# The end of the first scan: one queue stores, a second queue loads, and the last two steps are copied inside the chip

## The chip, the cores and the metric

One core of one Trainium2 chip runs the kernel. The figure is the device time of one execution in microseconds (us); for the kernel before it is 720.22 us, the median of 3 runs (719.98 to 722.74).

## The reference, cut to what matters

`x` has 128 sequences (B) of 64 steps (T) with 256 features (D). Four layers follow one another, each added to its own input:

```python
x = x + rnn(x)        # h = tanh(h @ Wh + x_t @ Wx + b), h0 = cond: a scan over the 64 steps
x = x + mod(x)        # E = x.reshape(b, in_f, img_size): the 64*256 numbers of one sequence read anew
                      # as 256 rows of 64; w = weight * y, normalised over the rows;
                      # einsum('boi,bil->bol', w, E), and the result read back as 64 steps of 256
x = x + gru(x)        # a scan with three gates, and a projection of the state every fourth step
x = x + gated(x)      # a second gated scan
```

The second layer mixes all steps of a sequence, because its contraction index runs over the 256 rows into which the whole sequence is cut, four rows to each step. It therefore needs the first scan's output of every step before it can finish one product.

## The kernel before, in words

All of `x` is held in SBUF as `X`: 128 partitions (half of the features), 64 steps, 2 halves `c`, 128 sequences. `out_x`, `x1_rows` and `l1_rows` are in DRAM. In the profile `x1_rows` reads `x_rows`, and `l1_rows` reads `l_rows`.

**First scan.** Step t of the scan goes TensorE (PE), ScalarE (ACT, tanh into `hT`, L425), PE. VectorE (DVE) adds `hT` to `X` at L582 and raises `x1_ready`, once for each step. A step takes 1.79 us.

**From columns to rows.** The second layer needs `E`: 128 partitions, 2 halves, 8192 numbers, where each partition is one of the 256 rows. A row of `E` is 64 partitions of one (t, c) of `X`, so the data goes through DRAM. SyncE (SP) does all of it on its one queue, in program order. For each group of 4 steps it waits for `x1_ready`, then stores the group with two DMAs of 256 KB, one for each `c` (`store_x1`, L249). Then it waits until the group before has landed in DRAM and loads its 16 rows into `E` with two DMAs of 8 rows (`load_e`, L258). The last group, steps 60 to 63, is stored step by step (64 KB twice, semaphores `last_stored`), and each step is loaded as 4 rows of 32 KB (`load_e_step`, L266). The semaphore `e_first` counts the loads of groups 0 to 7 into `E[:, 0]`, and `e_second` those of groups 8 to 15 into `E[:, 1]`.

**Second layer.** GpSimd (POOL) multiplies `E[:, 0]` by `y` in 16 pieces of 512 columns while the scan still runs. DVE does so with `E[:, 1]` at L587, after a wait for all of `e_second`. On PE a product takes two parts: `modulate(n, 0)` reads `E[:, 0]` and `modulate(n, 1)` reads `E[:, 1]`. There are 32 products and 8 PSUM banks: PE does part 0 of products 0 to 7 first, then part 1 of these eight, and then both parts of one product after the other. The profile shows each part as two matmuls of 128x512. DVE evacuates each product with the gain (L597), SP stores it to `l1_rows` and later loads it back by steps (`L1T`).

**Before the third layer.** When the scan is over, ACT multiplies `X` in place by a power of two, 4 steps at a time (L448), each group when its stores have landed. POOL adds `L1T` to `X` (L364), and the two remaining scans then run interleaved to the end. Their first matmuls read `x_hi`.

```python
for g in range(last):
    store_x1(GROUP * g, GROUP, x1_stored[g % 4])
    if g >= 1:
        if g == 9:
            sp.wait_ge(w_lo_ready, CHUNKS)
        wait_stored(g - 1)
        load_e(g - 1, e_first if g <= 8 else e_second)
```

Of the kernel before, what the change touches and what calls it, by code (L numbers as in the profile page):

```python
# [12 lines left out]
B = 128  # L13
D = 256
KC = D // P
T = 64
# [7 lines left out]
GROUP = 4  # L24
# [2 lines left out]
SLOTS = 8  # L27
MODS = 4
W_HIGH_AT = 24
E_SECOND = 32 * 7 + 16 * GROUP  # L30
B_BANKS = (6, 7, 2, 3, 4, 5, 0, 1) * 3 + (7, 0, 1, 2, 6, 5, 3, 4)
LATE = 2 * NG - 2
C_AT = 2
# [2 lines left out]
def build_kernel(nc, a, out):  # L36
# [6 lines left out]
    with ctx:  # L43
# [3 lines left out]
        def sem(name):  # L47
            return ctx.enter_context(nc.semaphore(name))

        X = sb("X", [P, T, KC, B])  # L50
# [79 lines left out]
        rnn_h = [sem(f"rnn_h{f}") for f in range(KC)]  # L130
        x1_ready = sem("x1_ready")
        x1_stored = [sem(f"x1_stored{i}") for i in range(4)]
        last_stored = [sem(f"last_stored{i}") for i in range(GROUP)]
        e_first = sem("e_first")
        e_second = sem("e_second")
        xmax_ready = sem("xmax_ready")
# [91 lines left out]
        def flat(tile):  # L228
            return tile.rearrange("p c b -> p (c b)")

        block = ctx.enter_context(nc.Block())

        @block.sync
        def _(sp):
            for i, (first, end) in enumerate(X_CHUNKS):
                if i == 1:
                    sp.dma_start(small[:, :], a["small"]).then_inc(small_loaded, 16)
                if i == 5:
                    half = Z0 + 6
                    sp.dma_start(W[:, 0:half * CW], a["w"][:, 0:half * CW]).then_inc(w_loaded[0], 16)  # L240
                    sp.dma_start(W[:, half * CW:], a["w"][:, half * CW:]).then_inc(w_loaded[1], 16)
                sp.dma_start(X[:, first:end, :, :], a["x"][:, first:end, :, :]).then_inc(x_loaded[i], 16)

            x1_t = x1_rows.rearrange("(t c h) (l b) -> (h l) t c b", c=KC, h=2, b=B)

            def store_x1(first, count, done):
                sp.wait_ge(x1_ready, first + count)
                for c in range(KC):
                    sp.dma_start(x1_t[:, first:first + count, c, :], X[:, first:first + count, c, :]  # L249
                                 ).then_inc(done, 16)  # L250

            def wait_stored(g):
                sp.wait_ge(x1_stored[g % 4], 32 * (g // 4 + 1))

            def load_e(g, landed):
                for j in range(2):
                    at = 64 * j + 32 * (g // 4 % 2) + g % 4
                    sp.dma_start(E[at:at + 29:4, g // 8, :], x1_rows[16 * g + 8 * j:16 * g + 8 * j + 8, :]  # L258
                                 ).then_inc(landed, 16)

            last = T // GROUP - 1
            def load_e_step(j):
                t = GROUP * last + j
                at = 64 * (j // 2) + 32 + 16 * (j % 2) + 3
                sp.wait_ge(last_stored[j], 32)
                sp.dma_start(E[at:at + 13:4, 1, :], x1_rows[4 * t:4 * t + 4, :]).then_inc(e_second, 16)  # L266

            for g in range(last):
                store_x1(GROUP * g, GROUP, x1_stored[g % 4])
                if g >= 1:  # L270
                    if g == 9:
                        sp.wait_ge(w_lo_ready, CHUNKS)
                    wait_stored(g - 1)
                    load_e(g - 1, e_first if g <= 8 else e_second)
            store_x1(GROUP * last, 1, last_stored[0])
            wait_stored(last - 1)
            load_e(last - 1, e_second)
            store_x1(GROUP * last + 1, 1, last_stored[1])
            store_x1(GROUP * last + 2, 1, last_stored[2])
            load_e_step(0)  # L280
            load_e_step(1)
            store_x1(GROUP * last + 3, 1, last_stored[3])
            load_e_step(2)
            load_e_step(3)

            def store_mod(n):
                m, g = n // NG, n % NG
                sp.wait_ge(mod_ready, n + 1)
                sp.dma_start(l1_rows[m * P:(m + 1) * P, g * 512:(g + 1) * 512],
                             mod[:, n % MODS, :, :]).then_inc(mod_stored[n % MODS], 16)  # L290

            def load_l1(t):
                rows = l1_rows[4 * t:4 * t + 4, :].rearrange("(c h) (l b) -> (h l) c b", c=KC, b=B)
                if t >= SLOTS:
                    sp.wait_ge(x2_ready, t - SLOTS + 1)
                sp.dma_start(L1T[:, t % SLOTS, :].rearrange("p (c b) -> p c b", b=B), rows
                             ).then_inc(l1_loaded[t % SLOTS], 16)

            for n in range(NG):
                store_mod(n)  # L300
            for i in range(MODS):
                sp.wait_ge(mod_stored[i], 16 * (NG // MODS))
            for t in range(SLOTS):
                load_l1(t)
            for n in range(NG, 2 * NG):
                store_mod(n)

            def store_out(first, end):
                sp.wait_ge(x4_ready, end)
                sp.dma_start(out[:, first:end, :, :], X[:, first:end, :, :]).then_inc(stored, 16)  # L310

            for t in range(T):
                if t + SLOTS == T // 2:
                    for i in range(MODS):
                        sp.wait_ge(mod_stored[i], 16 * (2 * NG // MODS))
                if t + SLOTS < T:
                    load_l1(t + SLOTS)
                if t % GROUP == GROUP - 1 and t >= 2 * GROUP - 1:
                    store_out(t - 2 * GROUP + 1, t - GROUP + 1)
            for t in range(T - GROUP, T - 1):  # L320
                store_out(t, t + 1)
            sp.wait_ge(last_ready, 1)
            sp.dma_start(out[:, T - 1, :, :], X[:, T - 1, :, :]).then_inc(stored, 16)
            sp.wait_ge(stored, 16 * (T // GROUP - 1 + GROUP))

        @block.gpsimd
        def _(pool):
# [7 lines left out]
            for nth in range(REFINEMENTS):  # L335
                if nth:
# [15 lines left out]
            pool.wait_ge(x_peak, 1)  # L352
            pool.partition_all_reduce(peak_all[:, XP:], peak[:, XP:], P, bass.bass_isa.ReduceOp.max
                                      ).then_inc(x_peak_shared, 1)
            pool.wait_ge(e_first, 32 * 8)
            for g in range(NG):
                e = E[:, 0, g * 512:(g + 1) * 512].rearrange("p (l b) -> p l b", b=B)
                pool.tensor_tensor(e, e, y[:, 0, :].unsqueeze(1).to_broadcast([P, NL, B]), ALU.mult
# [45 lines left out]
        def _(act):  # L404
# [15 lines left out]
            for t in range(T):  # L420
# [5 lines left out]
                                         bias=b0[:, f:f + 1], scale=1.0).then_inc(rnn_h[f], 1)  # L426
                if W_HIGH_AT <= t < W_HIGH_AT + CHUNKS:
                    weight_high(t - W_HIGH_AT)

            def gate(dst, bank, func, column, b, ready):  # L430
                for f in range(KC):
# [8 lines left out]
            act.wait_ge(scales_ready, 2)  # L440
            for g in range(T // GROUP):
                if g < T // GROUP - 1:
                    act.wait_ge(x1_stored[g % 4], 32 * (g // 4 + 1))
                else:
                    for stored_step in last_stored:
                        act.wait_ge(stored_step, 32)
                x = X[:, GROUP * g:GROUP * (g + 1), :, :].rearrange("p t c b -> p (t c b)")
                nc.scalar.activation(x, x, ACT.Copy, scale=scale[:, SA:SA + 1]).then_inc(x_scaled, 1)  # L448
            input_hi(0)
# [482 lines left out]
```

## Time and profile before

| what | us |
|---|---|
| median of 3 runs | 720.22 |
| the profiled execution's own time | 722.0 |
| its span, first to last instruction | 720.4 |
| PE busy in the span | 704.8 |
| DVE, ACT, POOL busy | 503.2, 423.3, 388.2 |

Times in rows count from the span's start. A chain row shows when a piece of the chain that ended last begins, how long it lasts and what it is. SPq is SP's instruction that issues a DMA; "DMA" is the stretch from there until the data has landed and the semaphore is up. In a timeline row the bracket at the end gives the idle time of the engine before it and what ended it.

### The profile page before, as it was taken

The numbers are of one execution on the slowest core, as the hardware profiler recorded it, in microseconds if no ns is written. First come the engines' busy times: TensorE is split into PE (matmuls) and PEld (weight loads), VectorE is DVE, ScalarE is ACT, GpSimd is POOL, SyncE is SP. The second block draws the span as 40 slices with busy tenths as digits, with TensorE's granted clock in tenths as the row PEclk, the third lists the DMA queues.
The fourth block names the chain that finished last, engine by engine and source line by source line (L and its number), as shares of the span: only waits on it lengthen the run. The fifth ranks groups of instructions, "written<-read, shape, count | busy, mean of one in ns | idle before, by whom it ended". The sixth has DMA issues, their size and how long they took to land.

```text
span 720.4 us, 24960 instructions
## 1 busy us (share of the span) xinstructions
PE 704.8 (98%) x10574; PEld 671.0 (93%) x10574; DVE 503.2 (70%) x1188; ACT 423.3 (59%) x1085; POOL 388.2 (54%) x484
## 2 busy tenths in 40 slices
PE   9999999699999999999999999999999999999995
PEld 9999998244899999999999999999999999999995
DVE  3686643574577777777777777777777777777775
ACT  2336435700376766667666766667666666766663
POOL 1400092001276676666666666767666667666663
PEclk9999999899999999999999999999999999999998
DMA  9964445256201010101011010101010110100010
GB/s 351 411 226 168 146 147 177 69 194 218 104 17 47 24 47 16 47 16 54 17 47 36 28 46 25 47 17 46 17 54 16 47 46 18 46 3 33 2 39 23
DMA packets 44527, 56.40 MB, mean 78 GB/s; under 512 B 2944, under 2 KB 36736, under 8 KB 43392
## 3 DMA queue, kind: packets, MB, share of 16 engines
q1 hardware_dynamic: 43840, 53.89, 21.1%
q8 instruction: 83, 1.36, 0.8%
q10 hardware_dynamic: 576, 0.92, 0.4%
q14 instruction: 28, 0.23, 0.1%
HBM read 29.63 MB, written 25.17 MB: 76 GB/s over the span
## 4 chain that ended last, share of the span: by engine, by line
PE 96%; DMA 2%; SPq 0%; DVE 0%; ACT 0%; POOL 0%; issue 0%; DVEq 0%; ACTq 0%; POOLq 0%
PE bank L724 96%; DMA x_rows<-X 2%; DMA E<-x_rows 1%; ACT outT L432 0%; SPq L249 0%; SPq L258 0%; POOL oh L393 0%; DVE E L587 0%; POOL x_lo L396 0%; ACT hT L425 0%; SPq L266 0%; DVE h L646 0%; DVE X L582 0%; DVE bank L652 0%; DVE X L656 0%
## 5 line engine op out<-in xcount | busy, mean ns | idle before, releaser
L724 PE MATMUL bank<-x_hi,W_hi 128*128 128x128 f16 x1536 | 220.6, 220 | 2.3 <-POOL x_lo L396 2.3
L724 PE MATMUL bank<-x_hi,W_lo 128*128 128x128 f16 x1536 | 220.5, 220 | 0.0
L724 PE MATMUL bank<-h_hi,W_hi 128*128 128x128 f16 x1340 | 185.6, 219 | 0.0
L724 PE MATMUL bank<-h_hi,W_lo 128*128 128x128 f16 x1340 | 185.6, 219 | 0.0
L724 PEld LDWEIGHTS bank<-x_hi,W_hi 128*128 128x128 f16 x1536 | 150.8, 98 | 3.0 <-POOL x_lo L396 2.5
L724 PEld LDWEIGHTS bank<-x_hi,W_lo 128*128 128x128 f16 x1536 | 150.8, 98 | 0.7 <-issue 0.7
L724 PE MATMUL bank<-x_lo,W_hi 128*128 128x128 f16 x1536 | 148.9, 220 | 0.0
L432 ACT ACTIVATE bank<-bank,small,undo_sum 128x128 f32<-128x128 f32 x286 | 106.2, 428 | 61.1 <-PE bank L724 61.1
L724 PEld LDWEIGHTS bank<-h_hi,W_lo 128*128 128x128 f16 x1340 | 131.1, 98 | 0.0
L724 PEld LDWEIGHTS bank<-h_hi,W_hi 128*128 128x128 f16 x1340 | 131.1, 98 | 0.0
L724 PE MATMUL bank<-h_lo,W_hi 128*128 128x128 f16 x1340 | 129.7, 219 | 0.0
L369 POOL TENSOR_TENSOR x_lo<-X,x_hi 128x256 f16<-128x256 f32 x64 | 43.0, 672 | 125.5 <-ACT x_hi L438 125.5
L724 PEld LDWEIGHTS bank<-x_lo,W_hi 128*128 128x128 f16 x1536 | 102.3, 98 | 0.0
L432 ACT ACTIVATE cT<-bank,small,undo_sum 128x128 f32<-128x128 f32 x128 | 51.5, 452 | 74.2 <-PE bank L724 74.2
L724 PEld LDWEIGHTS bank<-h_lo,W_hi 128*128 128x128 f16 x1340 | 88.2, 98 | 0.9
L389 POOL TENSOR_TENSOR X<-X,h 128x256 f32<-128x256 f32 x64 | 61.4, 960 | 50.5 <-DVE h L633 50.5
L425 ACT ACTIVATE hT<-bank,small 128x128 f32<-128x128 f32 x128 | 40.1, 364 | 70.0 <-PE bank L724 68.9
L364 POOL TENSOR_TENSOR X<-X,L1T 128x256 f32<-128x256 f32 x64 | 49.2, 770 | 50.4 <-DMA L1T<-l_rows 50.4
L432 ACT ACTIVATE outT<-bank,small,undo_sum 128x128 f32<-128x128 f32 x128 | 51.6, 453 | 34.2 <-PE bank L724 34.2
L724 PE MATMUL bank<-X,w 128*128 128x128 f32 x512 | 68.1, 277 | 0.0
L724 PE MATMUL bank<-hT,w 128*128 128x128 f32 x504 | 66.7, 275 | 0.3 <-ACT hT L425 0.3
L724 PE MATMUL bank<-E,w1T 128*128 128x512 f32 x128 | 57.7, 610 | 7.1 <-DVE E L587 7.1
(95 smaller groups left out, 1289.3 us busy)
## 6 DMA issues: line engine op xcount, KB each, us to landing
l_rows<-mod SPq DMA_DIRECT2D x32, 256.0 KB, 2.0
L1T<-l_rows SPq DMA_DIRECT2D x64, 128.0 KB, 2.1
x_rows<-X SPq DMA_DIRECT2D x30, 256.0 KB, 3.0
E<-x_rows SPq DMA_DIRECT2D x30, 256.0 KB
out_x<-X SPq DMA_DIRECT2D x15, 512.0 KB, 2.7
X<-in_x SPq DMA_DIRECT2D x3, 2048.0 KB, 26.3
E<-in_w SPq DMA_DIRECT2D x1, 1792.0 KB, 17.5
E<-in_w SPq DMA_DIRECT2D x1, 1536.0 KB, 12.1
```

Source lines behind the costliest of these rows:

```text
L364: pool.tensor_tensor(flat(X[:, t, :, :]), flat(X[:, t, :, :]), L1T[:, t % SLOTS, :], ALU.add).then_inc(x2_ready, 1)
L369: pool.tensor_tensor(x2_lo[:, t % 2, :], flat(X[:, t, :, :]), x2_hi[:, t % 2, :], ALU.subtract).then_inc(x2_lo_ready, 1)
L389: pool.tensor_tensor(flat(X[:, t, :, :]), flat(X[:, t, :, :]), h2[:, t % 2, :], ALU.add).then_inc(x3_ready, 1)
L425: nc.scalar.activation(hT[:, t % 4, f, :], banks[t % 3 * 2 + f][:, 0:B], ACT.Tanh, bias=b0[:, f:f + 1], scale=1.0).then_inc(rnn_h[f], 1)
L432: last = nc.scalar.activation(dst[:, f * B:(f + 1) * B], bank[:, f * B:(f + 1) * B], func, bias=b[:, f:f + 1], scale=undo_sum[:, column:co ...
L724: return nc.tensor.matmul(dst, lhsT, rhs, start=start, stop=True, skip_group_check=True)
```

## The change

1. **Stores.** Each store of a group is one DMA of 512 KB instead of two of 256 KB, since `(t, c)` is now one dimension. Steps 60 and 61 are stored with one DMA each. Steps 62 and 63 are not stored at all.
2. **Loads of groups 0 to 12** stay on SP. The rows get other partitions of `E`: groups 4 to 7 and 12 to 15 lie in partitions 32 to 95 and are loaded with one DMA of 16 rows; the others (`g % 8 < 4`) lie in the outer partitions and are loaded with two of 8. The inputs `y` and `w1` are laid out to match on the host.
3. **Loads of groups 13 and 14, and of steps 60 and 61,** are issued by ACT. The two groups go behind its tanh of steps 58 and 61 (`SCALAR_LOADS`), the two steps behind its tanh of step 63.
4. **Steps 62 and 63** go straight from `X` into `E` (`copy_rows`): each copy takes 64 partitions of one (t, c) and writes one partition of `E` (64 pieces of 512 bytes, 32 KB). There are eight of them, six on SP and two on ACT.
5. **A new wait.** ACT's scaling of the last group of `X` also waits for `e_second`, since the copies read `X`.

The diff, cut to its core:

```diff
-E_SECOND = 32 * 7 + 16 * GROUP
+E_FIRST = 32 * 4 + 16 * 4
+E_SECOND = 32 * 4 + 16 * 3 + 16 * 2 + 16 * 8
+SCALAR_LOADS = {58: 13, 61: 14}
...
+        def load_e(queue, g):
+            landed = e_first if g < 8 else e_second
+            queue.wait_ge(x1_stored[g % 4], 16 * (g // 4 + 1))
+            if g % 8 < 4:
+                for j in range(2):
+                    at = 96 * j + g % 4
+                    queue.dma_start(E[at:at + 29:4, g // 8, :], x1_rows[16 * g + 8 * j:16 * g + 8 * j + 8, :]
+                                    ).then_inc(landed, 16)
+            else:
+                at = 32 + g % 4
+                queue.dma_start(E[at:at + 61:4, g // 8, :], x1_rows[16 * g:16 * g + 16, :]).then_inc(landed, 16)
+
+        def e_step_at(j):
+            return 32 + 16 * j + 3
+
+        def copy_rows(queue, j, c):
+            t = T - GROUP + j
+            queue.wait_ge(x1_ready, t + 1)
+            for h in range(2):
+                at = e_step_at(j) + 4 * (2 * c + h)
+                queue.dma_start(E[at:at + 1, 1, :].rearrange("p (l b) -> p l b", b=B),
+                                X[64 * h:64 * h + 64, t, c, :]).then_inc(e_second, 16)
+
+        def load_e_step(queue, j):
+            t = T - GROUP + j
+            at = e_step_at(j)
+            queue.wait_ge(last_stored[j], 16)
+            queue.dma_start(E[at:at + 13:4, 1, :], x1_rows[4 * t:4 * t + 4, :]).then_inc(e_second, 16)
...
-                for c in range(KC):
-                    sp.dma_start(x1_t[:, first:first + count, c, :], X[:, first:first + count, c, :]
-                                 ).then_inc(done, 16)
+                sp.dma_start(x1_t[:, KC * first:KC * (first + count), :],
+                             X[:, first:first + count, :, :].rearrange("p t c b -> p (t c) b")).then_inc(done, 16)
...
-                if g >= 1:
+                if 1 <= g <= 13:
                     if g == 9:
                         sp.wait_ge(w_lo_ready, CHUNKS)
-                    wait_stored(g - 1)
-                    load_e(g - 1, e_first if g <= 8 else e_second)
-            store_x1(GROUP * last, 1, last_stored[0])
-            wait_stored(last - 1)
-            load_e(last - 1, e_second)
-            store_x1(GROUP * last + 1, 1, last_stored[1])
-            store_x1(GROUP * last + 2, 1, last_stored[2])
-            load_e_step(0)
-            load_e_step(1)
-            store_x1(GROUP * last + 3, 1, last_stored[3])
-            load_e_step(2)
-            load_e_step(3)
+                    load_e(sp, g - 1)
+            for j in range(2):
+                store_x1(GROUP * last + j, 1, last_stored[j])
+            copy_rows(sp, 2, 0)
+            copy_rows(sp, 2, 1)
+            copy_rows(sp, 3, 0)
...
+                if t in SCALAR_LOADS:
+                    load_e(act, SCALAR_LOADS[t])
+            load_e_step(act, 0)
+            copy_rows(act, 3, 1)
+            load_e_step(act, 1)
...
-                        act.wait_ge(stored_step, 32)
+                        act.wait_ge(stored_step, 16)
+                    act.wait_ge(e_second, E_SECOND)
```

The first place is the end of SP's part in the scan: in the kernel before, from the load of group 14 on (`x1_stored2`) to the last load of a step.

```order
L258 DMA E<-x1_rows 8x8192 [waits x1_stored2]
L258 DMA E<-x1_rows 8x8192
L249 DMA x1_rows<-X 128x128 [waits x1_ready]
L249 DMA x1_rows<-X 128x128
L249 DMA x1_rows<-X 128x128 [waits x1_ready]
L249 DMA x1_rows<-X 128x128
L266 DMA E<-x1_rows 4x8192 [waits last_stored0]
L266 DMA E<-x1_rows 4x8192 [waits last_stored1]
L249 DMA x1_rows<-X 128x128 [waits x1_ready]
L249 DMA x1_rows<-X 128x128
L266 DMA E<-x1_rows 4x8192 [waits last_stored2]
L266 DMA E<-x1_rows 4x8192 [waits last_stored3]
```

In the changed kernel SP's part ends with these rows: the load of group 12, the stores of group 14 and of steps 60 and 61, and six copies.

```order
L243 DMA E<-x1_rows 16x8192 [waits x1_stored0]
L279 DMA x1_rows<-X 128x8x128 [waits x1_ready]
L279 DMA x1_rows<-X 128x2x128 [waits x1_ready] x2
L253 DMA E<-X 1x64x128 [waits x1_ready]
L253 DMA E<-X 1x64x128
L253 DMA E<-X 1x64x128 [waits x1_ready]
L253 DMA E<-X 1x64x128
L253 DMA E<-X 1x64x128 [waits x1_ready]
L253 DMA E<-X 1x64x128
```

On SP the waits for landed stores (`last_stored`) are gone behind the load of group 12, and it waits for `x1_ready` alone.

The second place is ACT from the tanh of step 61 on; `rnn_sum` is PE's sum of a step. Before, the scaling of `X` stands right behind the last tanh:

```order
L425 ACTIVATE hT<-bank3,small 128x128 [waits rnn_sum1]
L425 ACTIVATE hT<-bank4,small 128x128 [waits rnn_sum0,x1_ready]
L425 ACTIVATE hT<-bank5,small 128x128 [waits rnn_sum1]
L425 ACTIVATE hT<-bank0,small 128x128 [waits rnn_sum0,x1_ready]
L425 ACTIVATE hT<-bank1,small 128x128 [waits rnn_sum1]
L448 ACTIVATE X<-X,scale 128x1024 [waits x1_stored0,scales_ready]
```

In the changed kernel:

```order
L434 ACTIVATE hT<-bank3,small 128x128 [waits rnn_sum1]
L243 DMA E<-x1_rows 16x8192 [waits x1_stored2]
L434 ACTIVATE hT<-bank4,small 128x128 [waits rnn_sum0,x1_ready]
L434 ACTIVATE hT<-bank5,small 128x128 [waits rnn_sum1]
L434 ACTIVATE hT<-bank0,small 128x128 [waits rnn_sum0,x1_ready]
L434 ACTIVATE hT<-bank1,small 128x128 [waits rnn_sum1]
L260 DMA E<-x1_rows 4x8192 [waits last_stored0]
L253 DMA E<-X 1x64x128 [waits x1_ready]
L253 DMA E<-X 1x64x128
L260 DMA E<-x1_rows 4x8192 [waits last_stored1]
L463 ACTIVATE X<-X,scale 128x1024 [waits x1_stored0,scales_ready]
```

A wait for the landed store of group 14 now stands between the tanh of steps 61 and 62, and four DMA issues with their waits stand ahead of the scaling.

## Rows read from the trace of the kernel before

**Rows 1.** Chain that ended last, across the end of the scan (start, us, what)

```profile
115.87 0.36 SPq L249
116.28 3.02 DMA x_rows<-X
...
119.32 0.63 SPq L258
...
120.63 0.44 SPq L249
...
121.11 5.10 DMA x_rows<-X
...
126.23 0.56 SPq L266
...
126.83 0.44 SPq L249
...
127.32 3.59 DMA x_rows<-X
...
130.92 3.88 DMA E<-x_rows
...
134.83 0.70 DVE E L587
```

**Rows 2.** Timeline of PE, the second layer's products

```profile
121.44 7.03 PE L724 MATMUL bank<-E,w1T 128*128 128x512 f32 x16
135.58 46.82 PE L724 MATMUL bank<-E,w1T 128*128 128x512 f32 x104 [7.10 <-DVE E L587]
```

**Rows 3.** Windows (us; busy of PE, PEld, DVE, ACT, POOL; clock, DMA share, GB/s)

```profile
132.00:132.50 0.50, 0.00 (x0) 0.00 (x0) 0.00 (x0) 0.50 (x2) 0.00 (x0) 1.00 1.06 262
132.50:133.00 0.50, 0.00 (x0) 0.00 (x0) 0.00 (x0) 0.50 (x1) 0.00 (x0) 0.66 0.00 0
...
135.58:139.50 3.92, 3.92 (x5) 1.85 (x6) 3.92 (x7) 3.14 (x4) 0.00 (x0) 0.50 0.00 0
139.50:182.24 42.74, 42.74 (x101) 18.72 (x100) 25.46 (x43) 0.42 (x1) 2.73 (x4) 1.00 0.53 197
...
124.00:125.00 1.00, 1.00 (x4) 0.50 (x3) 0.00 (x0) 1.00 (x2) 0.00 (x0) 1.00 0.14 52
```

**Rows 4.** Timeline of ACT and DVE around the scan's last steps

```profile
118.24 0.62 ACT L425 ACTIVATE hT<-bank,small 128x128 f32<-128x128 f32 x2 [1.16 <-PE bank L724]
120.03 0.63 ACT L425 ACTIVATE hT<-bank,small 128x128 f32<-128x128 f32 x2 [1.16 <-PE bank L724]
121.48 0.62 ACT L425 ACTIVATE hT<-bank,small 128x128 f32<-128x128 f32 x2 [0.83 <-PE bank L724]
...
120.78 0.43 DVE L582 TENSOR_TENSOR X<-X,hT 128x256 f32<-128x256 f32 x1 [1.36 <-ACT hT L425]
122.24 0.43 DVE L582 TENSOR_TENSOR X<-X,hT 128x256 f32<-128x256 f32 x1 [1.03 <-ACT hT L425]
```

**Rows 5.** DMA issues by line (ns, min/median/max), over the scan

```profile
L258 SPq DMA_DIRECT2D E<-x_rows x30: 603/626/1043, 37.6 to 120.0; - x30
L249 SPq DMA_DIRECT2D x_rows<-X x36: 360/444/9241, 22.1 to 127.3; - x36
```

**Rows 6.** DMA page: landing of `L1T`; packets from 80 to 84 us

```profile
L1T<-l_rows SPq DMA_DIRECT2D x64, 128.0 KB, 2.1
...
DMA packets 1064, 0.79 MB, mean 197 GB/s; under 512 B 32, under 2 KB 1056, under 8 KB 1056
...
q1 hardware_dynamic: 1064, 0.79, 65.0%
```

**Rows 7.** Timeline behind the restart: DVE, ACT and POOL

```profile
134.83 4.91 DVE L587 TENSOR_TENSOR E<-E,y 128x512 f32<-128x512 f32 x8 [12.17 <-DMA E<-x_rows]
...
121.99 16.72 ACT L448 ACTIVATE X<-X,scale 128x1024 f32<-128x1024 f32 x16
...
163.58 1.41 POOL L364 TENSOR_TENSOR X<-X,L1T 128x256 f32<-128x256 f32 x2 [50.43 <-DMA L1T<-l_rows]
```

More of the change, by code:

```diff
@@ L132, in build_kernel @@
         x1_stored = [sem(f"x1_stored{i}") for i in range(4)]
-        last_stored = [sem(f"last_stored{i}") for i in range(GROUP)]
+        last_stored = [sem(f"last_stored{i}") for i in range(2)]
         e_first = sem("e_first")
@@ L242, in _ @@
                 sp.dma_start(X[:, first:end, :, :], a["x"][:, first:end, :, :]).then_inc(x_loaded[i], 16)
-            x1_t = x1_rows.rearrange("(t c h) (l b) -> (h l) t c b", c=KC, h=2, b=B)
+            x1_t = x1_rows.rearrange("(n h) (l b) -> (h l) n b", h=2, b=B)
             def store_x1(first, count, done):
                 sp.wait_ge(x1_ready, first + count)
-                for c in range(KC):
-                    sp.dma_start(x1_t[:, first:first + count, c, :], X[:, first:first + count, c, :]
-                                 ).then_inc(done, 16)
@@ L252, in wait_stored @@
[L252 to L259, printed above, removed]
-            last = T // GROUP - 1
[L262 to L266, printed above, removed]
+                sp.dma_start(x1_t[:, KC * first:KC * (first + count), :],
+                             X[:, first:first + count, :, :].rearrange("p t c b -> p (t c) b")).then_inc(done, 16)
@@ L354, in _ @@
                                       ).then_inc(x_peak_shared, 1)
-            pool.wait_ge(e_first, 32 * 8)
+            pool.wait_ge(e_first, E_FIRST)
             for g in range(NG):
@@ L442, in _ @@
                 if g < T // GROUP - 1:
-                    act.wait_ge(x1_stored[g % 4], 32 * (g // 4 + 1))
+                    act.wait_ge(x1_stored[g % 4], 16 * (g // 4 + 1))
                 else:
                     for stored_step in last_stored:
-                        act.wait_ge(stored_step, 32)
+                        act.wait_ge(stored_step, 16)
+                    act.wait_ge(e_second, E_SECOND)
                 x = X[:, GROUP * g:GROUP * (g + 1), :, :].rearrange("p t c b -> p (t c b)")
@@ L902 @@
     q = np.arange(P)
-    group, row = 4 * (q // 32 % 2) + q % 4, 8 * (q // 64) + q // 4 % 8
+    inner = (q >= 32) & (q < 96)
+    group = np.where(inner, 4, 0) + q % 4
+    row = np.where(inner, (q - 32) // 4, np.where(q < 32, q // 4, (q - 64) // 4))
     order = np.concatenate([16 * group + row, P + 16 * group + row])
```

## The prediction

> **What bounds the kernel now.** I read the chain of waits first. It is PE nearly everywhere, with one break: at the end of the first scan it leaves PE, goes through SP's queue and DMAs, and comes back to PE with the second layer [rows 1]. The timeline of PE shows the price. PE has done its first 16 matmuls of the second layer at 121.44 + 7.03 = 128.47, then sits idle for 7.10 us until DVE has multiplied the first piece of `E[:, 1]`, and starts again at 135.58 [rows 2].
>
> The windows show a second price. In the idle time the granted clock was still 1.00 (2.4 GHz) up to 132.5 and began to fall between 132.5 and 133.0. PE then worked from 135.58 to 139.50 at 0.50 (1.2 GHz), after which the clock was 1.00 again [rows 3]. Those 3.92 us at half clock cost 1.96 us. As a cross-check, the 104 matmuls from 135.58 to the third layer at 182.24 are 46.66 us; less 1.96 that is 44.70, or 0.43 us each, the same as 7.03 / 16 = 0.44 before the gap [rows 2, 3]. So behind the gap PE is bound by its own work, and the gap costs 7.11 + 1.96 = 9.07 us in all. This is the most that the change can bring.
>
> What fills the gap is one queue. The last add to `X` is done at 122.24 + 0.43 = 122.67 [rows 4], but SP issues the store of step 63 only at 126.83. Before that it had waited for group 14 to land (until 119.30), for step 61 to land (5.10 us, behind the load of group 14), and issued everything in between. Then come 3.59 us for the store to land and 3.88 us for the load of its rows, and DVE may start at 134.83 [rows 1].
>
> **The change part by part.**
>
> *Stores as one DMA.* Two issues at 0.44 us (at least 0.36, [rows 5]) become one. Group 14's store is issued at 115.87 and landed at 119.30 before [rows 1]. One DMA of twice the pieces should land no later, and no earlier than 3.02 us after its issue, so at 118.9 to 119.3. SP is not on the path in the earlier groups, where this is worth nothing.
>
> *Loads of groups 13 and 14 on ACT.* ACT has 1.16 us of idle time between two steps' tanh, which waits for PE [rows 4]. An issue took 0.63 us typically and 1.04 at most [rows 5], so group 13 behind step 58 fits even at the most. For group 14, ACT is free at 118.24 + 0.62 = 118.86, waits for the store until 119.3 at the latest, issues until 119.95, and the tanh of step 62 is due at 120.03 [rows 4]. That is 0.08 us of room. Queued behind this wait are the tanh of steps 62 and 63, and PE and all copies wait for those. If the issue took the 1.04 us, ACT would be 0.3 us late. I take 0, and keep 0 to 0.3.
>
> *Steps 62 and 63 by copy.* Step 62 of `X` is ready at 120.78 + 0.43 = 121.21, step 63 at 122.67 [rows 4]. The trace has no copy inside the chip. An issue lies between 0.36 and 1.04 us [rows 5]; I take 0.44 plus 0.04 between two, as for a store [rows 1]. SP issues four copies of step 62 from 121.25, two of step 63 until 124.1, the last beginning at 123.65. Landing lies between 2.1 us (`L1T`, pieces of 512 bytes, [rows 6]) and 3.88 us (a load of 32 KB rows, [rows 1]), so 125.8 to 127.5. With the dearest issues the last copy starts at 121.25 + 5 x 1.04 = 126.5 and lands at 130.4 at most. I take the cheap issue, since the pieces are like a store's but fewer.
>
> *Steps 60 and 61 on ACT.* Its tanh is over at 122.10 [rows 4]. The load of step 60 takes 0.56 [rows 1], the two copies of step 63 need `X` at 122.67, which has just come, and take 2 x 0.48. So the load of step 61 begins at 123.66, if its store has landed. That store can be issued at about 119.47 (step 61 of `X` is one step of 1.79 us ahead of step 62's 121.21) and lands 3.02 to 5.10 us later, at 122.5 to 124.6 [rows 1, 4]. The 5.10 was behind two DMAs of 8 rows; now the load beside it is one of 16 rows, so I take about 123.5, in time. The load lands 3.88 us after 123.66, at 127.54. One correction: in the load at 130.92 of before, data moved only from 132.0 on, 131 KB (262 GB/s in 0.5 us), and the share of 1.06 x 0.5 us x 16 engines = 8.5 engine-us makes 2.1 us for each of the four rows [rows 3]. If the rows of steps 60 and 61 share engines, the second ones start at 125.5 instead of 125.0. So `e_second` is full at 127.5 to 128.1; I take 128.1, and up to 129.3 with a late store or dear issues.
>
> The Trainium skill has a rule on this ("DMA: Bandwidth & Descriptors", section "Why a DMA increments its semaphore by 16 and not by 1"): a DMA from such a queue runs on the largest number of engines up to 16 that divides the slowest dimension larger than one on both sides, the lowest-numbered first. By it, a step's load is on the same four engines each time, as in my correction, and a copy, whose 64 pieces are that dimension, is on all 16.
>
> *Restart.* From the last landing to PE took 135.58 - 134.81 = 0.77 us (the landing is 130.92 + 3.88 and rounding, [rows 1, 2]). So PE restarts at 128.1 + 0.77 = 128.87 instead of 135.58, which is 6.71 us, and with 0.4 us idle instead of 7.1 the clock has no reason in these rows to fall: 1.96 us more. The sum is **8.7 us**.
>
> *What could take it back.* ACT starts its 16.72 us of scaling about 2.3 us later (124.25 for 121.99) and ends near 141; its wait for `e_second` is over long before the last group. Its first reader is POOL at 163.58 - 8.7 = 154.9, so 14 us cover this [rows 7]. Behind the restart DVE does eight pieces in 4.91 us, 0.6 each, while PE takes 0.86 for each part [rows 2, 7], so PE stays the slower and is not starved. Everything up to the third layer moves as a block, and the rest is PE's own work.
>
> The profiled execution took 722.0 us in all, for a span of 720.4: 722.0 - 8.7 = 713.3. The median is 1.8 us lower than that execution, 720.22, so the forecast is 720.22 - 8.7 = **711.5 us**. Its own range runs from the full 9.07 us (711.15) to a landing at 129.3 (restart at 130.1, gain 7.5, so 712.7).
>
> **The rivals.**
>
> *A, late, but the clock holds.* Dear copy issues or slow landing put `e_second` at 129.3 to 131.7. PE restarts before 132.5, up to which the clock held in the kernel before [rows 3], so the gain is 7.44 down to 5.1: 712.8 to 715.1. For it speaks the bound of 130.4 above, and that both queues' transfers are in flight at once. Against it: engine share was 0.14 from 124 to 125, when the scan's traffic was over [rows 3].
>
> The skill says in the same page, section "Issuing engines are not separate DMA queues", that transfers from several queues run on the same 16 engines and interleave, and that a second issuer saves issue time alone. By that, moving transfers to ACT would buy nothing where the engines are full, and the case would be A. But most of the 15 us from 119.3 to 134.8 are SP's waits for landings in program order [rows 1].
>
> *B, the clock falls anyway.* `e_second` at 131.7 to 134.0: PE restarts at 132.5 to 134.8, the clock falls, the gain is 3.1 to 0.8: 717.1 to 719.4. It needs a copy that takes twice the time of any load here.
>
> *C, hidden.* The second layer starts early, but the third starts as before, for example by the `L1T` loads; about 720.2. Against it: `L1T` is there at 163.58 and PE comes at 182.24 [rows 2, 7], 18 us of cover.
>
> *D, slower: the copies queue on one engine.* Each writes a single partition; if each is therefore carried by one engine, the same for all, they run one after another. A piece of 512 bytes costs: from 80 to 84 us the share was 65.0% x 4 us x 16 = 41.6 engine-us; 8 rows of 32 KB (1064 - 1056 packets) at 2.1 are 17; 24.6 are left for 1024 pieces, 24 ns each [rows 3, 6]. Eight copies of 64 pieces are 12.3 us, two rows of steps 60 and 61 on that engine 4.2. From 122.6 (121.25 and 1.3 until data moves) that ends at 139.1, landed at 139.5, PE at 140.3: 4.7 us later than before, 724.9. It decides as soon as the last copy lands after 134.81.
>
> **How the numbers follow.** My forecast 0.65, A 0.19, B 0.05, C 0.04, D 0.07. The range 710.7 to 715.1 holds the first two, 0.84. It begins 0.45 us under the greatest gain, for the scatter of the runs (0.24 us between the two lower ones). About 0.5% (3.6 us) is what a measurement of this kernel can tell from no change. Faster by more: 0.65 + 0.19 and a little of B at its early end, 0.85. Within: most of B, and C, 0.08. Slower: D, 0.07.
>
> **What would show it.** Right: PE's gap between the 16th and 17th matmul of the second layer under 1.6 us; clock 1.00 throughout; the third layer's first matmul near 173.5; ACT's tanh of step 62 at 120.0 to 120.3; copies with an issue under 0.5 us and landed within 3.9 us; the last landing a load of step 61. Wrong: a landing after 129.3 (A), a window under 1.00 (B), copies that land one after another (D), or an ACT that stands at its wait for group 14 past 119.4, which would move the end of the scan itself.

## The result, and the profile after

| | us |
|---|---|
| changed kernel, median of 7 runs | 715.93 (713.49 to 717.54) |
| kernel before, median of 7 runs | 722.01 (719.98 to 722.74) |
| ratio, with its 95% interval | 0.9919 (0.9899 to 0.994) |
| profiled execution after, its own time and span | 714.14, 712.3 |
| profiled execution before | 722.0, 720.4 |

The change is faster by 0.8%, some 5.9 us by the ratio (4.3 to 7.3 by its interval). I had said 8.7 us and 711.5; 715.93 lies outside the range, which ended at 715.1.

The chain of the changed kernel across the end of the scan (start, us, what) answers to [rows 1]:

```profile
116.00 3.73 DMA x_rows<-X
119.73 0.02 issue
119.75 0.48 ACTq L243
...
120.34 0.63 ACT hT L434 x2
...
121.09 0.44 DVE X L597
...
121.55 0.53 SPq L253
...
122.12 1.43 SPq L253
...
123.59 0.60 SPq L253
...
124.23 0.60 SPq L253
...
124.87 0.59 SPq L253
...
125.51 4.77 DMA E<-X
...
130.30 0.70 DVE E L602
```

The two waits for landed stores are gone from SP's part, as intended, and the path has moved. It now starts at the store of group 14, for which ACT waits, and then runs through SP's six copies one by one to the landing of the last. The load of step 61, which I had expected last, is not on it. (All these transfers count up the one semaphore `e_second`, so the profile puts the last landing down to the DMA issued last. A run below with a semaphore for each bears it out, by a narrow margin.)

The timeline of ACT and PE in the changed kernel, beside [rows 2] and [rows 4]:

```profile
118.36 0.62 ACT L434 ACTIVATE hT<-bank,small 128x128 f32<-128x128 f32 x2 [1.16 <-PE bank L739]
119.75 0.48 ACTq L243 DMA_DIRECT2D E<-x_rows  x1
120.34 0.62 ACT L434 ACTIVATE hT<-bank,small 128x128 f32<-128x128 f32 x2 [1.35 <-PE bank L739]
...
121.75 7.03 PE L739 MATMUL bank<-E,w1T 128*128 128x512 f32 x16
...
131.04 12.28 PE L739 MATMUL bank<-E,w1T 128*128 128x512 f32 x28 [2.26 <-DVE E L602]
```

ACT had 1.35 us between two tanh where 1.16 are PE's: its wait for group 14 cost the scan 0.19 us. PE's gap is 2.26 us instead of 7.10, and it restarts at 131.04 instead of 135.58, which is 4.54 us.

Windows of the changed kernel (busy of PE, PEld, DVE, ACT, POOL, then clock, DMA share, GB/s), beside [rows 3]:

```profile
129.00:131.00 2.00, 0.00 (x0) 0.00 (x0) 0.70 (x2) 2.00 (x3) 0.00 (x0) 1.00 0.03 8
131.00:132.00 1.00, 0.96 (x2) 0.48 (x3) 1.00 (x2) 1.00 (x2) 0.00 (x0) 1.00 0.00 0
132.00:133.00 1.00, 1.00 (x4) 0.51 (x3) 1.00 (x3) 1.00 (x2) 0.00 (x0) 1.00 0.00 0
133.00:135.00 2.00, 2.00 (x6) 0.82 (x5) 2.00 (x4) 2.00 (x3) 0.00 (x0) 1.00 0.00 0
```

The clock stays at 1.00 (2.4 GHz) across the gap of this execution. The third layer starts at 175.78 instead of 182.24, so 6.46 us earlier: 4.54 and 1.92 for the clock. The medians show about as much (6.1, and 5.9 by the ratio). That the clock stays up over so short a gap is not sure in every execution, as a later run shows.

The two profiles differ by 8.1 us of span, though. Nearly all of the other 1.6 us arises at the very end. First the kernel before, then the changed one:

```profile
708.00:710.00 2.00, 0.18 (x2) 0.18 (x3) 0.65 (x3) 1.37 (x4) 1.49 (x3) 0.88 0.02 4
710.00:712.00 2.00, 2.00 (x21) 2.00 (x20) 1.97 (x4) 0.00 (x0) 1.78 (x3) 0.50 0.03 8
712.00:714.00 2.00, 2.00 (x31) 2.00 (x29) 0.01 (x1) 0.00 (x0) 0.88 (x1) 0.77 0.12 40
```

```profile
703.00:705.00 2.00, 1.62 (x29) 1.62 (x30) 1.89 (x5) 0.00 (x0) 1.78 (x3) 1.00 0.04 8
705.00:707.00 2.00, 2.00 (x40) 2.00 (x37) 0.58 (x1) 0.73 (x2) 1.35 (x2) 1.00 0.00 0
```

PE idles 2.33 us before its last 72 matmuls in both. In the one profile the clock fell to 0.50 there and they took 5.65 us, in the other it did not and they took 4.19. The change does not touch this place; another execution of the changed kernel has the fall too (below). So it is scatter of about 1.5 us, which happened to favour the profile after.

### The profile page after: what moved, and what is told of

Read it like the earlier page. It is cut to its first block, busy times and chain, and to the rows that moved or that the text cites. A ratio compares the mean times of both kernels' runs of the same rounds, so it can differ in the third digit from the quotient of the medians.

```text
span 712.3 us, 24937 instructions
## 1 busy us (share of the span) xinstructions
PE 701.5 (98%) x10574; PEld 668.8 (94%) x10574; DVE 503.7 (71%) x1188; ACT 423.5 (59%) x1085; POOL 388.5 (55%) x484
## 4 chain that ended last, share of the span: by engine, by line
PE 97%; DMA 1%; SPq 1%; DVE 0%; ACT 0%; POOL 0%; issue 0%; ACTq 0%; DVEq 0%; POOLq 0%
PE bank L739 97%; DMA E<-X 1%; SPq L253 1%; DMA x_rows<-X 1%; ACT outT L446 0%; ACT hT L434 0%; DVE X L597 0%; POOL oh L402 0%; DVE E L602 0%; POOL x_lo L405 0%; ACTq L243 0%; DVE h L661 0%; DVE bank L667 0%; DVE X L671 0%; DVE X L664 0%
## 5 line engine op out<-in xcount | busy, mean ns | idle before, releaser
L446 ACT ACTIVATE hidT<-bank,small,undo_sum 128x128 f32<-128x128 f32 x128 | 51.6, 453 | 19.4 <-PE bank L739 19.4
## 6 DMA issues: line engine op xcount, KB each, us to landing
L1T<-l_rows SPq DMA_DIRECT2D x64, 128.0 KB, 2.1
```

The lines of the kernel that those rows point to most:

```text
L446: last = nc.scalar.activation(dst[:, f * B:(f + 1) * B], bank[:, f * B:(f + 1) * B], func, bias=b[:, f:f + 1], scale=undo_sum[:, column:co ...
```

## The experiments

The question is why the last copy lands at 130.27 and not by 127.5. The packets in the changed kernel's trace gave the first suspicion: of the first copy's packets (64 pieces and 16 for the semaphore) 60 went out from 122.7 to 123.3, and the others later, while the 32 KB rows of step 60 were moving. My theory was that the copies stand behind those rows on four of the DMA engines; the rival was that a write into one partition is slow in itself.

### The rows out of the way

```diff
-            t = T - GROUP + j
+            t = 36 + j
...
-            queue.wait_ge(last_stored[j], 16)
+            queue.wait_ge(x1_stored[1], 16 * 3)
...
+                if t in (50, 51):
+                    load_e_step(act, t - 50)
...
-            load_e_step(act, 0)
             copy_rows(act, 3, 1)
-            load_e_step(act, 1)
```

> The changed kernel, but the rows of steps 60 and 61 are not loaded at the end: ACT loads rows of steps 36 and 37 in their place, behind its tanh of steps 50 and 51. So the output is wrong in these rows, and behind the scan only the eight copies and their issues are left. Theory (the copies' last pieces stand behind the 32 KB rows on four engines): the last copy lands about 2 to 2.5 us after its issue instead of 4.77, so at 127.5 to 128, PE's gap in front of its restart is nearly gone (2.3 us before), and the time is 2 us under that of the changed kernel: 0.988 to 0.990 of the kernel before. Rival (eight writes of one partition each are themselves slow, one after another, about 1.2 us each): the last copy still lands about 130, the time stays that of the changed kernel, 0.992.

Measured: 713.64 us, ratio 0.9889 (0.9868 to 0.9911). The chain of this run:

```profile
121.48 0.54 SPq L253
...
122.06 1.53 SPq L253
...
125.71 3.58 DMA E<-X
...
129.31 0.70 DVE E L602
```

The last landing fell from 4.77 to 3.58 us. That difference of 1.2 is of two single profiles, and the landing alone scatters: 4.42 and 4.24 in later runs with the rows, 4.27 in a later one without. Steadier is the time from the first copy's issue to the last landing: 7.81 us here, and 8.05 in the later run without rows, against 8.70, 8.73 and 8.88 with them. So the rows cost 0.65 to 1.1 us. But 3.58 is not the 2 to 2.5 of the theory, and PE still had a gap of 1.34 us. Half of the theory fell.

### Sixteen copies, and none

In the first kernel steps 60 and 61 are copied too, in the second nothing is.

```diff
-                store_x1(GROUP * last + j, 1, last_stored[j])
-            copy_rows(sp, 2, 0)
-            copy_rows(sp, 2, 1)
+                copy_rows(sp, j, 0)
+                copy_rows(sp, j, 1)
+            copy_rows(sp, 2, 0)
             copy_rows(sp, 3, 0)
...
-            load_e_step(act, 0)
+            copy_rows(act, 2, 1)
             copy_rows(act, 3, 1)
-            load_e_step(act, 1)
```

> Steps 60 and 61 are copied inside the chip as well: 16 copies, 12 on SP (steps 60 and 61 whole, one half of 62 and of 63) and 4 on ACT, no store and no load of rows for the last group. Theory (the row loads on four engines held the copies up): the last copy is issued near 124.5 to 125.5 and lands 2 to 2.5 us later, at 127 to 128, so PE restarts with a gap under 0.5 us and the time is about 2 us under the changed kernel's, 0.988 to 0.990 of the kernel before. Rival (each copy takes 1.2 us on its queue): 12 copies on SP need 14 us from 119, so the last lands at 133 or later and the time is 3 us or more over the changed kernel's, 0.996 or more.

Measured: 715.70 us, 0.992 (0.989 to 0.9949); the last copy was issued at 125.81 and landed 4.39 us later. Neither expectation was met. With no row load at all behind group 14 the landing is much as in the changed kernel, so something in the copies themselves is slow; but twelve in a row at 1.2 us each would have ended later.

```diff
-            for j in range(2):
+            for j in range(GROUP):
                 store_x1(GROUP * last + j, 1, last_stored[j])
-            copy_rows(sp, 2, 0)
-            copy_rows(sp, 2, 1)
-            copy_rows(sp, 3, 0)
+            load_e_step(sp, 3)
...
             load_e_step(act, 0)
-            copy_rows(act, 3, 1)
             load_e_step(act, 1)
+            load_e_step(act, 2)
```

> The changed kernel without any copy: SP stores all four last steps, ACT loads steps 60, 61 and 62, SP loads step 63 when it has landed. If the gain of the change came from the two queues and not from the copies: the store of step 63 is issued at 123.0, lands near 126, and its rows land 3.9 us later near 130, so PE restarts near 130.7 and the time is that of the changed kernel, 0.992. If the copies brought the gain: the four row loads queue on the same four engines at 2.1 us each, the last lands at 132 or later, and the time is 2 us or more over the changed kernel's, 0.995 or more.

Measured: 718.51 us, 0.9948 (0.9927 to 0.9969). The profiled execution was the fastest of eight (714.5; the others took 717.8 to 720.4): there the store of step 63 landed after 3.77 us, its rows after 3.98, and PE restarted at 131.38. The other seven had a mean clock of 0.993 to 0.996 where this one had 1.000, which fits a clock that fell more often, but no profile shows where. By the medians two queues (with merged DMAs) and no copies bring 3.6 us and the copies another 2 or so; the two intervals overlap, so the share of the copies is likely, not shown.

### The clock by itself

The kernel before, with seven products of a zero matrix in PE's gap (14 matmuls in the profile; the lines that make the matrix are left out):

```diff
+            for _ in range(7):
+                mm(banks[B_BANKS[0]][:, :], zeros[:, :], E[:, 0, 0:512])
             for n in range(8):
                 pe.wait_ge(ey_second, n + 1)
                 modulate(n, 1).then_inc(mod_sum, 1)
```

> The kernel before with seven more matmuls of a zero matrix on PE, put into its idle gap (7 x 0.86 = 6.0 us of the 7.1); they add zero to a bank. Theory (1.96 us of the gain are the clock that fell in the gap): the granted clock stays 1.00 from 128 to 140 and the time is 2 us under the kernel before, 0.997. Rival (the half clock was covered by DVE's eight pieces, or falls anyway): no change, 1.000.

```profile
134.00:140.00 6.00, 5.81 (x14) 2.51 (x14) 6.00 (x11) 4.67 (x5) 0.00 (x0) 1.00 0.00 0
```

Measured: 718.85 us, 0.9961 (0.9945 to 0.9977), so 1.7 to 4.0 us faster, though PE does 6 us more work. The clock was 1.00 from 120 to 142. The interval holds the 1.96 us of the prediction, and this step holds. (In the profile PE restarted at 134.62, 0.96 earlier than in the profile before, since the DMAs landed sooner there; the edit does nothing to that.)

### Where each copy's time goes

The changed kernel, with a semaphore for each copy and each step load, so that the trace tells every landing apart:

```diff
-                                X[64 * h:64 * h + 64, t, c, :]).then_inc(e_second, 16)
+                                X[64 * h:64 * h + 64, t, c, :]).then_inc(copied[4 * (j - 2) + 2 * c + h], 16)
```

> The changed kernel with a semaphore of its own for each of the eight copies and the two step loads, so that the profile shows when each has landed; nothing else changes, so the time is that of the changed kernel. Theory (the copies stand behind the 32 KB rows): the copies issued first, before the rows' data moves, land about 2 us after their issue, and only those issued from 123.5 on take 3.5 to 4.8 us. Rival (writing 32 KB into one partition is slow in itself): the first copy already takes over 3 us.

Measured: 717.93 us, 0.9936 (0.9914 to 0.9959). The first two copies on SP, and all eight (KB each and us from issue to landing; then min, median and max):

```profile
E<-X SPq DMA_DIRECT2D x1, 32.0 KB, 2.8
E<-X SPq DMA_DIRECT2D x1, 32.0 KB, 6.3
DMA to landing us min/median/max: 2.8/4.9/6.3
```

The second copy, issued at 122.70, needed 6.3 us. The semaphore events of this trace tell what held it. A copy counts its semaphore up in 16 events. Twelve of the second copy's had come by 126.9, and the last four came from 128.7 to 129.0, right behind the four of step 60's rows (128.0 to 128.6). The last copy was the same: twelve by 129.1, and four from 130.5 to 130.8, behind step 61's rows, which had landed at 130.3. So the theory was right in kind: a quarter of a copy stands behind the rows, in all but the first of the eight. Step 61's load itself, issued at 124.92, needed 5.4 us.

This profile shows one thing more, and so does the one without row loads below (PE's row behind the gap, with its idle time; then a window in the first):

```profile
132.08 2.41 PE L745 MATMUL bank<-E,w1T 128*128 128x512 f32 x4 [2.72 <-DVE E L606]
134.00:140.00 6.00, 6.00 (x12) 2.48 (x11) 6.00 (x11) 6.00 (x7) 0.00 (x0) 0.76 0.23 87
```

```profile
130.12 4.11 PE L745 MATMUL bank<-E,w1T 128*128 128x512 f32 x5 [2.07 <-DVE E L606]
```

The clock fell here after PE had been idle for 2.72 and for 2.07 us: it was 0.50 from 133.5 to 136.9, and from 130.2 to 133.6, which costs 1.7 us each time. After idle times of 2.26, 2.42 and 2.75 us (the two profiles of the changed kernel and that of the kernel without copies) it did not. So with a gap of this length an execution may or may not pay for the clock, and the medians are a mix of both.

The same semaphores without the row loads:

> The same semaphores, but the rows of steps 60 and 61 are taken early from steps 36 and 37 (output wrong in these rows). With the rows out of the way the last copy landed 3.6 us after its issue. If only the queue in front of it counts, each copy lands 2 to 2.5 us after issue where none stands before it; if a write into a single partition is slow, all take 3 us or more, and the later ones no more than the first.

```profile
DMA to landing us min/median/max: 3.8/4.5/5.3
```

Measured: 715.14 us, 0.9918 (0.9893 to 0.9944). All copies, the first included, take 3.8 us or more, and no four of a copy's sixteen events stand apart from the rest. And with 64 destination partitions instead of one, in a spare tile:

```diff
-                queue.dma_start(E[at:at + 1, 1, :].rearrange("p (l b) -> p l b", b=B),
+                queue.dma_start(scratch[64 * h:64 * h + 64, 2 * (j - 2) + c, :],
```

> As the run with rows taken early and semaphores of their own, but the copies of steps 62 and 63 go into 64 partitions of a spare tile, and their rows of E are taken early from steps 38 and 39 (output wrong in all four steps). Same number of DMAs, same 64 pieces of 512 bytes. Theory (single-partition writes cost nothing extra): issue stays 0.6 us each and the last lands as with one partition, 3.6 us. Rival (the single destination partition is the cost): issue falls to the 0.36 us of a store and the last copy lands 2.0 to 2.5 us after its issue, at 126 to 127, and PE's gap is gone; the time is 0.986 to 0.988 of the kernel before.

Measured: 712.12 us, 0.9881 (0.9855 to 0.9908). The landings, the end of the chain, and PE:

```profile
DMA to landing us min/median/max: 1.8/1.9/3.0
```

```profile
125.96 1.86 DMA scratch<-X
...
128.39 0.70 DVE E L606
```

```profile
129.14 5.42 PE L745 MATMUL bank<-E,w1T 128*128 128x512 f32 x12 [0.15 <-DVE E L606]
```

The same number of DMAs of the same pieces, issued at much the same intervals, lands in 1.9 us instead of 4.5 (medians; the slowest took 3.0 here, the quickest 3.8 there). The packets agree: without rows the last packet of the copies was over at 126.2 and the last landing came at 128.87, 2.65 us behind it; with 64 partitions these were 127.5 and 127.82, 0.3 apart. So the single destination partition is the cost, and most of it is paid behind the packets. The destination tile changed with it, and PE was reading `E` at the time; a copy into 64 partitions of `E` was not run. The issue, 0.6 us, is the same either way, so that part of the rival was wrong. From the first issue to the last landing the eight copies take 127.82 - 121.75 = 6.1 us here, 8.05 into single partitions without rows (120.82 to 128.87), and 8.7 with them (121.55 to 130.28 in the changed kernel).

The Trainium skill ("SBUF — State Buffer", section "Door 1: The DMA port swizzle") says that the bandwidth of a DMA depends on how many of SBUF's 16 ports its partitions reach. By it a copy into one partition reaches one port, a sixteenth of the width, whatever the number of engines that write it. The runs agree with a limit of this kind, 1.9 us against 4.5. Whether it is the port or the partition was not tried.

### Other divisions of the work

Step 63 alone is copied, step 62 goes through DRAM behind the rows of step 60:

```diff
+            load_e(sp, 14)
+            load_e_step(sp, 0)
+            store_x1(GROUP * last + 2, 1, last_stored[2])
-            copy_rows(sp, 2, 0)
-            copy_rows(sp, 2, 1)
             copy_rows(sp, 3, 0)
+            load_e_step(sp, 2)
...
-            load_e_step(act, 0)
+            load_e_step(act, 1)
             copy_rows(act, 3, 1)
-            load_e_step(act, 1)
```

> Step 63 alone is copied (four copies, two on each queue); steps 60, 61 and 62 go through DRAM; the load of group 14 is back on SP, so ACT's tanh of step 62 has no wait before it. If the number of copies and issues behind the scan is what holds the changed kernel at 130.3: the last row load (step 62, store issued 121.3, landed about 124.3) lands at 128.2 to 128.8, PE restarts at 129.0 to 129.6 against 131.0, and the time is 1.5 to 2.3 us under the changed kernel's, 0.989 to 0.990 of the kernel before. Rival: three steps of rows at 2.1 us on the same four engines, behind group 14's, push the last landing to 130 or later, and nothing is gained, 0.992.

```profile
121.33 6.59 DMA x_rows<-X
127.93 3.83 DMA E<-x_rows
```

Measured: 717.17 us, 0.9949 (0.9929 to 0.9969). The rival's end came, by another link: the store of step 62 took 6.59 us, behind the 16 rows of group 14 and the four of step 60. Then the same with 60 and 61 copied as well, so that copies stand ahead of that store in place of step 60's rows. Group 14's rows still do:

```diff
+            copy_rows(sp, 0, 0)
+            copy_rows(sp, 0, 1)
+            load_e(sp, 14)
+            copy_rows(sp, 1, 0, (0,))
+            store_x1(GROUP * last + 2, 1, last_stored[2])
+            copy_rows(sp, 1, 0, (1,))
-            copy_rows(sp, 2, 0)
-            copy_rows(sp, 2, 1)
             copy_rows(sp, 3, 0)
+            load_e_step(sp, 2)
...
+            copy_rows(act, 1, 1, (1,))
             copy_rows(act, 3, 1)
...
+                if t == 62:
+                    copy_rows(act, 1, 1, (0,))
```

> Steps 60, 61 and 63 are copied (60 and most of 61 while the scan still runs), step 62 goes through DRAM with no row loads ahead of its store. Behind the scan there are four copies of step 63, one of 61 and one row load instead of eight copies and two row loads. Theory (the single destination partition costs each copy 1 to 2 us, and the copies stand in line): fewer writes behind the scan bring the last copy to 127 or 128; the store of step 62 (6.6 us to land behind three row loads in the run with step 63 alone copied) lands within 4 us, its rows 3.9 us later at 129, so PE restarts at 129.5 to 130, 0.990 of the kernel before. Rival (the copies of 60 and 61 that are still in line hold up group 14 and the store of step 62): its landing takes 5 us or more, PE restarts at 131 or later, 0.993 or more.

Measured: 717.04 us, 0.9935 (0.9914 to 0.9956), the store 6.38 us, PE's restart at 132.56. The rival's outcome came. How much of it the copies did is not shown, because group 14's load stood ahead of the store in both runs, and with that load alone ahead the store of step 61 took 5.10 us in the kernel before, 5.06 in the next run and 4.04 in the one without copies. What step 60's rows or the copies added on top is 1.3 to 2.6 us, in either run.

The merging alone, all on SP in the old order (the diff is against the kernel before; the merged store and load are as in the changed kernel):

```diff
             store_x1(GROUP * last, 1, last_stored[0])
-            wait_stored(last - 1)
-            load_e(last - 1, e_second)
+            load_e(sp, last - 1)
```

> The merged stores and the 16-row loads alone: everything stays on SP in the order of the kernel before, all four last steps go through DRAM, no copies. Theory (the gain came from leaving SP's waits out of the last steps, the merging is only company): the waits for group 14 and step 61 stay on SP, the landing of step 61 gains at most the 2 us by which one 16-row load is shorter than two of 8 rows, so PE restarts 0 to 2 us earlier and the time is 0.996 to 1.000 of the kernel before. Rival (the merging brings most of the gain): PE restarts near 131 and the time is 0.992.

Measured: 720.99 us, 0.9985 (0.997 to 0.9999). PE restarted at 133.63 with the clock fallen as before (0.50 from 132 to 136). So the merging brings 1.1 us (0.1 to 2.2), a fifth of the gain. What the second queue adds is read off the run without copies: merged too, and 0.9948 where this one has 0.9985, with intervals just apart. Both store all four last steps; the difference is that the loads of groups 13 and 14 and of steps 60 to 62 no longer hold SP at their waits.

The changed kernel again, as the mark for its neighbours:

> The changed kernel once more, as the mark for its neighbours on the same chip: 0.992 of the kernel before, PE's gap 2.3 to 2.8 us in the profile.

Measured: 716.11 us, 0.9926 (0.9903 to 0.9948). The end of its chain, and the window in which its clock fell near the end of the kernel:

```profile
116.66 4.05 DMA x_rows<-X
120.73 0.48 ACTq L243
...
126.99 4.42 DMA E<-X
```

```profile
706.00:708.00 2.00, 2.00 (x21) 2.00 (x20) 0.69 (x1) 0.00 (x0) 1.47 (x2) 0.50 0.00 0
```

ACT's wait for group 14 and the landing of the last copy are much as in the first profile after. The fall of the clock at the end, which that one did not have, is here again: it belongs to the execution, not to the change.

Finally the order that these runs point to: group 14 and the rows of step 60 on SP ahead of all copies, those of step 61 on ACT ahead of its two, and no wait in ACT's last tanh.

```diff
-SCALAR_LOADS = {58: 13, 61: 14}
+SCALAR_LOADS = {58: 13}
...
+            load_e(sp, 14)
+            load_e_step(sp, 0)
             copy_rows(sp, 2, 0)
...
-            load_e_step(act, 0)
-            copy_rows(act, 3, 1)
             load_e_step(act, 1)
+            copy_rows(act, 3, 1)
```

> The changed kernel with the load of group 14 and of step 60 on SP, ahead of the copies, and the load of step 61 on ACT ahead of its copies. ACT's tanh of step 62 has no wait before it. Theory: the 32 KB rows cost the last copy about 1.2 us (4.77 against 3.58 us to landing without them) and ACT's wait costs the scan 0.2 to 0.5 us; moved ahead, the rows are out of the way of the last copies, PE restarts 0.5 to 1.5 us earlier, 0.990 to 0.991 of the kernel before. Rival (the eight writes into one partition each set the end, wherever the rows stand): e_second full at 129.5 to 130.5 as before, and the time differs by less than 0.5 us from the changed kernel's.

```profile
119.91 0.63 ACT L436 ACTIVATE hT<-bank,small 128x128 f32<-128x128 f32 x2 [1.16 <-PE bank L740]
...
130.18 4.13 PE L740 MATMUL bank<-E,w1T 128*128 128x512 f32 x9 [1.83 <-DVE E L603]
```

Measured: 713.89 us, 0.9898 (0.9875 to 0.9921), against 716.11 for the changed kernel on the same chip. It is the fastest complete version; that it beats the changed kernel is likely, but their intervals overlap (0.9921 and 0.9903). The scan is free of ACT's wait (1.16 us again). The copies are issued faster, the last at 124.40, but it takes 5.01 us to land, so from the first issue to the last landing it is still 8.3 us. Both sides had a part: without ACT's wait the first copy is issued earlier (121.12 against 121.55 and 122.53 in the two profiles of the changed kernel), the order took some 0.4 off the 8.7, and the eight single-partition writes stay.

## Why the prediction was right or wrong

- **The price of the gap, 7.11 us idle and 1.96 us of clock:** held. The third layer began 6.46 us earlier for 4.54 us of restart, and the run with zero matmuls in the gap was 2.8 us faster than before (1.7 to 4.0).
- **"Steps 62 and 63 by copy":** this is the step that failed. It had the last copy issued at 123.65 and landed at 125.8 to 127.5. Measured: issued at 125.51, landed at 130.27. Of the 2.8 us beyond the later bound 1.9 are the issue and 0.9 the landing, 4.77 us against at most 3.88.
- **Its landing:** I had bounded it by rows of other shapes, pieces that went to many partitions and whole 32 KB rows. Many pieces into one partition is a shape for which no row of the trace spoke. The copies' median was 4.9 us where each was seen, 4.5 without rows beside them, and 1.9 into 64 partitions, just under my lower bound of 2.1. In that last run, which has no late row loads either, PE's gap was 0.15 us, where I had forecast 0.4.
- **Its issue:** I took 0.44 us each. SP's took 0.53 to 0.60, and the second one 1.43; the first also began 0.3 late. My bound of 1.04 us covered their mean, not the one. Why the second is long stays open (last section).
- **"Steps 60 and 61 on ACT":** late too. The load of step 61 began at 124.50 instead of 123.66, and where it was seen alone it took 5.4 us to land, not 3.88. So quick copies alone would not have filled `e_second` at 128.1. I had allowed 0.5 us for the rows of the two steps sharing engines, and nothing for sharing them with the copies.
- **ACT's room of 0.08 us before the tanh of step 62:** I had let group 14 land in 3.02 to 3.43 us. As one DMA it took 3.73, and 3.2 to 4.05 in the other profiles. So ACT had 1.16 us (no wait at all) in two profiles with this order, 1.35 in this one and 1.64 to 1.66 in the others where PE needs 1.16: up to 0.5 us late, 0.2 over my bound of 0.3.
- **`e_second` at 128.1, in the end 130.27.** That is rival A (129.3 to 131.7, gain 7.44 to 5.1), and the gain of 5.9 lies in it. I gave it 0.19, and both halves of its condition came, dear issues and slow landings. But its reason for the clock, that it holds while PE restarts before 132.5, does not stand: in two profiles it fell with restarts at 132.08 and 130.12.
- **The steps behind the restart** held: DVE's eight pieces, ACT's later scaling and the `L1T` loads were on no path.
- **The level.** Three runs of before gave 720.22, seven gave 722.01. The forecast of 711.5 was 1.8 us too low for that alone; the rest of the 4.4 us is the gain that did not come. With the range's ends set on 722 the measured time would have been inside, but through rival A and not through the forecast's own steps. For the scatter of the runs I had left 0.45 us, judged from two of three; the seven of the changed kernel lie 4 us apart.
- **Rival D** (copies that run one after another on one engine) did not come. That each writes a single partition did make them slow, by another way and for some 2 us, not 16.

## What to carry to other kernels

A transfer's price can depend on how many partitions it writes: here 1.9 us against 4.5 for the same bytes and pieces. So look for a row with the same destination shape before taking another's landing. Where several queues feed one wait, rows and copies share engines, and the last quarter of seven copies came behind the rows; loading the rows first took some 0.4 us off. The store of one step, issued right behind group 14's load of 512 KB, took 4.0 to 5.1 us to land, and 1.8 ahead of it. And a gap of PE costs more than its length once the clock falls in it. Closing it partly can bring the clock's share as well, but with 2 to 3 us left that was the case in some executions only.

## What the runs showed of the hardware that I had not expected

- Eight copies of 32 KB, each into one partition: 4.5 us to landing (median), and 1.9 us when each goes to 64 partitions. The extra time lies behind the last packet: 2.0 and 2.65 us from there to the last landing in two profiles without late rows, against 0.3.
- A copy beside loads of four rows: twelve of its sixteen semaphore events come first, and the last four behind the rows' own, 1.4 to 2.3 us later (seven of the eight copies).
- One issue of a copy on SP took 1.25 to 1.66 us instead of 0.5 to 0.8 in each of the seven profiles in which copies went out and ACT issued group 14's load, and none did in the three in which SP issued it. ACT was issuing at the time (1.12 us in the changed kernel), but that alone is not the cause: ACT's first step load took 1.13 us also in the run "step 63 alone", where SP issued next to nothing meanwhile, and two queues that issued copies side by side there took 0.51 to 0.74 us each. The cause stays open.
- A store of 512 KB as one DMA issues in 0.36 us instead of twice 0.44, and landed 3.2 to 4.05 us after its issue, where the pair of 256 KB took 3.43 from the first issue.
- After an idle time of 2.33 us before the last 72 matmuls the clock fell to 0.50 in some executions and not in others: 5.65 against 4.19 us. In PE's gap it fell after 2.07 and 2.72 us and did not after 2.26, 2.42 and 2.75.
